# A perceiver layer on one core: halved ones products, expert weights as the moving operand, weight parts off VectorE

## The chip, the core and the metric

The kernel runs on one core of a Trainium2 chip. The metric is the device time of one execution in microseconds (us). A core has a matrix engine (TensorE; PE in the rows, with its weight loads as PEld), VectorE (DVE), ScalarE (ACT), GpSimd (POOL), and SyncE (SP), which issues the transfers. Each engine runs its own list of instructions in order, and a semaphore holds an instruction back until another engine has got far enough.

A matrix product here has a *stationary* operand, which is loaded into TensorE's 128x128 array, and a *moving* operand, which is streamed past it. Products that use only some rows or columns of the array (a *group* of 32 or 64) can run beside others that use the rest. The operands are float32, and each product of such operands leaves two records in the trace, one for each of two passes.

## The reference

Sixteen batches of 64 rows of 256, each with 256 rows of context; three residual blocks, each behind a layer norm:

```python
x = x + cross_attention(layernorm(x), ctx)     # 8 heads, each the difference of two softmaxes
x = x + self_attention(layernorm(x))           # two layers: causal; causal with a window
x = x + experts(layernorm(x))
# cross attention, per head
attn = softmax(q k.T)                          # 16 sub-heads of 16 columns, 256 keys
diff = attn[:, :, 0] - lambda_full * attn[:, :, 1]
attn = normalise(diff @ v) * 0.64 @ Wo.T
# experts: each of 64 slots picks one row of its group of 16
perm  = logits == max(logits over the 16 rows)
sel   = einsum('btd,btes->besd', grouped, perm)
inner = relu(einsum('besd,desf->besf', sel, f1) + bias)      # 256 -> 64 for each slot
out   = einsum('besf,esfd,btes->btd', inner, f2, perm)       # 64 -> 256, back to the rows
```

## The kernel before

The 1024 rows are eight tiles of 128 rows (two batches, or eight expert groups). The work on a tile has five steps. Step 0: norm, queries, keys, values, and the largest scores for the softmax. Step 1: cross attention itself. Steps 2 and 3: cross attention's output and self-attention layers 0 and 1. Step 4: expert logits, choice and `select`. The program is `first_turns()`, then `turn(t0, t1, t2, t3, t4)` for n = 2 to 6, and `last_turns()`. Each turn interleaves step 0 of tile n with step 1 of tile n-1, step 2 of tile n-2 and so on, so that all five steps run side by side in the middle of the run. The order of every engine is written out by hand, as lists of calls with their waits.

Step 1 of a tile has four *parts*, a batch and half of the heads each. For part i, `cross_scores` (L1810, L1817) leaves scores with keys on the partitions; ScalarE's `cross_probs` turns them into probabilities, a tile of 128 by 2 by 512 of which the last axis is two *key chunks* of 256. `cross_values(i, False)` multiplies them with the values, and `cross_values(i, True)` (L1832) with a block of ones, which gives the softmax's sums: 8 products of 128 columns each, four column groups side by side, the two key chunks accumulated.

The experts run in two halves, A (tiles 0 to 3) and B (tiles 4 to 7). For each, four calls of `expand` (L1916) have the weights `f1_w` (128x64) stationary and the selected rows `sel_t` (128x32) moving: 32 products, 64 records each. VectorE adds the bias as it copies the result out of its bank (`inner_biased`, L1218), ScalarE applies the relu (`inner_positive`). Four calls of `contract` (L1927) have the result (64x32) stationary and `f2_w` (64x256) moving: 16 products, 32 records. ScalarE and VectorE copy the results of A out (`slots_out_a`, `slots_out_v`), VectorE turns them into rows (`slots_to_rows`, L1231), `scatter` (L1938) puts them back to their rows, and `combined` (L1235) adds them to x, which is stored. Before, the calls of `expand` and `contract` of A stand among the scores, sums and self-attention of the last tiles; those of B are at the end.

At the start VectorE also splits the key and value weights into two parts, of which the second is what the first leaves (`key_weights` L1101 and L1103, and the end of `centre_values`), since keys, queries and values are computed from two parts each for accuracy. `kept_warm` (L1743) issues small products of zeros where TensorE would else stand idle.

Of the kernel before, what the change touches and what calls it, by code (L numbers as in the profile page):

```python
# [7 lines left out]
F32 = mybir.dt.float32  # L8
# [49 lines left out]
def constants():  # L58
# [34 lines left out]
    "probs0": 2, "scores0": 4, "probs1": 0, "scores1": 6, "probs2": 1, "scores2": 6,  # L93
    "probs3": 2, "scores3": 2, "values_of": 5, "sums": 4, "spread": 6, "cross_out": 0,
# [3 lines left out]
    "xf_t": 1, "logits": 1, "perm_t": 7, "sel0": 0, "sel1": 6, "xn_t": 1,  # L98
# [10 lines left out]
def perceiver_layer(nc, x, ctx_t, xq, xk, xv, xo, lam, norms, gq, kvd_t, kv_up, go, lqkv, lo_w,  # L109
                    ctrl, f1, f2, fbias, const, const_h, out):  # L110
    with ExitStack() as es:
# [101 lines left out]
        inner = [room[:, 2048 + i * 1024:3072 + i * 1024].rearrange("p (j r h g) -> p j r h g", j=4, r=4, h=2) for i in range(2)]  # L213
# [24 lines left out]
        def bc(ap, n):  # L238
# [6 lines left out]
          xk_parts  # L245
          s_hT_mm1 s_hT1 h_sq1 h_rs1 s_qkv_mm1 s_raw1 s_rotc1 s_rots1 s_sq1 s_vbd1 s_ss1 s_rn1 s_rot1 s_qk1
# [3 lines left out]
          s_probs0 s_pv_mm0 s_o20 s_o2T_mm0 s_o2T0 s_wo_mm0 h_second s_xh c_st_mm0 c_probs0 c_pv_mm c_sum_mm  # L250
          c_st_mm1 c_probs1 c_st_mm2 c_probs2 c_st_mm3 c_probs3 c_sums c_other c_own c_z c_att c_zz c_dev2 c_dz
          c_var_mm c_xrstd c_y c_xo_mm c_x2 c_mv c_rstd h_first k_mv k_rstd k_xn k_xnT_mm k_xnT k_q_mm k_qup k_qrest
          k_qhi k_qlo k_ctx_hi k_ctx_lo k_key_mm k_khi k_klo0 k_klo1 k_val_mm0 k_vx0 k_val_mm1 k_vx1 k_max_mm0
          k_nmax0 k_max_mm1 k_nmax1 k_max_mm2 k_nmax2 k_max_mm3 k_nmax3 k_nmparts k_nmT_mm k_nm e_f1_mm e_bi e_re
          e_f2_mm e_cp_a e_cp_v e_t e_px e_sc_mm e_y""".split()
# [41 lines left out]
        def _(sp):  # L297
# [32 lines left out]
            for done, n in enumerate((1, 0, 3, 2, 4, 5, 6, 7)):  # L330
                sp.wait_ge(S["e_y"], done + 1)
                sp.dma_start(out_d[n], x_all[:, n, :]).then_inc(S["y_stored"], 16)
# [4 lines left out]
        def _(pool):  # L337
# [34 lines left out]

            def choice_spread(n):
# [17 lines left out]
            def first_turns():  # L391
                pool.wait_ge(S["k_ctx_hi"], 1)
                ctx_lower()
                pool.wait_ge(S["k_qrest"], 1)
# [5 lines left out]
                pool.wait_ge(S["c_dev2"], 1)  # L400
                spread_and_eps()

            def last_turns():
                pool.wait_ge(S["h_second"], 5)
                x_and_h(4)
                pool.wait_ge(S["k_ctx_hi"], 8)
                ctx_lower()
                pool.wait_ge(S["s_raw1"], 5)
                sines(1)
                pool.wait_ge(S["s_raw0"], 6)  # L410
                sines(0)
                pool.wait_ge(S["k_qrest"], 8)
                queries_lower()
                pool.wait_ge(S["c_dev2"], 7)
                spread_and_eps()
                pool.wait_ge(S["s_xfhi"], 4)
                xf_lower()
                x_and_h(5)
                pool.wait_ge(S["s_raw0"], 7)
                sines(0)  # L420
                sines(1)
# [30 lines left out]
            def turn(t0, t1, t2, t3, t4):  # L452
                if t0 is not None:
                    pool.wait_ge(S["k_ctx_hi"], t0 + 1)
                    ctx_lower()
# [2018 lines left out]
```

## Time and profile before

| | |
|---|---|
| time, median of 3 runs | 320.46 us (319.94 to 321.31) |
| the profiled execution | 320.89 us, of which the span is 319.0 us and 1.89 us lie around it |
| TensorE busy | 289.2 us, 91% of the span |
| VectorE busy | 225.8 us, 71%; in a full turn 24.9 of 30.8 us; from 254 to 271 us more than TensorE |

The span falls into stretches by what TensorE has just finished. From 10 to 42 us the first tile fills the pipeline. From 42 to 188 us there are five turns of 25.4, 28.8 and three times 30.8 us. From 188 to 219 us runs the first stretch of the tail, with step 1 of tile 6; it ends as the first scores of tile 7 begin. Tile 7 then has its step 1 and its layer 0 (to 254 us), the chain of its layer 0 (to 271), of its layer 1 and its choice of experts (to 291), and the experts of B and the stores (to 319).

Times of a stretch are read as busy times of the engines in it. A gap in TensorE's time is idle time that the next instruction spent waiting; the view of waits names the semaphore's producer.

### The profile page before, as it was taken

To read this page: it belongs to the slowest core of one execution; us is meant where nothing else is said; L and a number is where in the kernel's file an instruction comes from. 1 tells how busy PE (TensorE), PEld (TensorE's weight loads), DVE (VectorE), ACT (ScalarE), POOL (GpSimd) and SP (SyncE) were. 2 spreads that over 40 slices of the span, in tenths; PEclk is the share of its full clock that TensorE was granted. 3 is DMA by queue.
4 is the path that set the end of the run, shared out by engine and by line. 5 is a ranking of instruction groups with operands and counts; after the bars stand their busy time and mean duration, and the time that the engine had idled before them with its cause. 6 is when DMAs were issued, how large, how long until landed. Compare 5 with 4: busy or idle time off the path is not lost.

```text
span 319.0 us, 10086 instructions
## 1 busy us (share of the span) xinstructions
PE 289.2 (91%) x4423; PEld 233.1 (73%) x4423; DVE 225.8 (71%) x462; ACT 170.1 (53%) x430; POOL 91.7 (29%) x148
## 2 busy tenths in 40 slices
PE   0689999999999999999999999899999978788935
PEld 0568878787887888787888787788788746465825
DVE  2785664875995998499849894997474699963162
ACT  1236467558547763965495659445844664533100
POOL 1424231325214430533062324301411130436000
PEclk9999999999999999999999999999999999999998
DMA  7999501002001100100020000000064000001002
GB/s 210 323 397 372 180 13 58 2 2 69 2 0 32 38 3 2 68 3 2 0 68 2 2 2 0 6 2 0 2 209 125 2 2 3 0 18 51 4 0 70
DMA packets 14332, 18.72 MB, mean 59 GB/s; under 512 B 1105, under 2 KB 13905, under 8 KB 14033
## 3 DMA queue, kind: packets, MB, share of 16 engines
q1 hardware_dynamic: 14288, 18.08, 17.0%
q8 instruction: 35, 0.57, 0.7%
q14 instruction: 9, 0.07, 0.1%
HBM read 17.02 MB, written 1.05 MB: 57 GB/s over the span
## 4 chain that ended last, share of the span: by engine, by line
PE 77%; DVE 16%; ACT 2%; DMA 2%; issue 2%; SPq 1%; POOL 0%; DVEq 0%; ACTq 0%
PE bank L1754 12%; PE bank L1832 8%; PE bank L1817 8%; PE bank L1762 7%; PE bank L1772 5%; PE bank L1748 5%; PE bank L1916 5%; PE bank L1878 4%; PE bank L1867 4%; DVE nmax L1130 4%; DVE sel_room L1231 3%; PE bank L1810 3%; PE bank L1793 3%; PE bank L1938 2%; PE bank L1782 2%; PE bank L1904 2%
## 5 line engine op out<-in xcount | busy, mean ns | idle before, releaser
L1130 DVE TENSOR_REDUCE nmax<-bank 128x4 f32<-128x1024 f32 x32 | 37.7, 1218 | 6.5 <-PE bank L1793 6.3
L370 POOL TENSOR_TENSOR ctx_lo<-f_w,ctx_hi 128x256 fp32r<-128x256 f32 x32 | 23.2, 754 | 57.9 <-ACT ctx_hi L518 57.9
L356 POOL TENSOR_TENSOR rot_s<-raw,cst 128x160 f32<-128x160 f32 x32 | 20.2, 654 | 27.1 <-ACT raw L542 26.9
L494 ACT ACTIVATE probs<-bank 128x1024 f32<-128x1024 f32 x24 | 24.3, 1014 | 5.3 <-PE bank L1817 4.6
L1754 PE MATMUL bank<-qkv_w,hn_t 128*128 128x384 f32 x64 | 23.2, 491 | 0.5 <-ACT hn_t L527 0.5
L383 POOL TENSOR_TENSOR room<-room 128x256 f32<-128x256 f32 x8 | 5.8, 727 | 60.0 <-ACT room L500 46.5
L363 POOL TENSOR_TENSOR q_lo<-room,cst 128x256 fp32r<-128x256 f32 x32 | 18.8, 617 | 10.3 <-DVE room L1115 10.3
L1817 PE MATMUL bank<-q_hi,k_hi 64*128 64x256 f32 x128 | 20.6, 319 | 0.0
L1772 PE MATMUL bank<-xv_hi,ctx_hi 128*128 128x256 f32 x64 | 19.5, 305 | 0.0
L1193 DVE TENSOR_TENSOR q_bd<-bank,cst 128x1024 f32<-128x1024 f32 x16 | 18.9, 1216 | 0.5 <-PE bank L1748 0.5
L1166 DVE TENSOR_TENSOR rot_c<-raw,cst 128x320 f32<-128x320 f32 x16 | 9.9, 627 | 13.0 <-ACT raw L542 12.9
L1772 PE MATMUL bank<-xv_lo,ctx_hi 128*128 128x256 f32 x64 | 18.1, 282 | 0.0
L1772 PE MATMUL bank<-xv_hi,ctx_lo 128*128 128x256 f32 x64 | 18.0, 281 | 0.0
L1817 PE MATMUL bank<-q_lo,k_hi 64*128 64x256 f32 x128 | 18.0, 278 | 0.0
L1817 PE MATMUL bank<-q_hi,k_lo 64*128 64x256 f32 x128 | 17.9, 277 | 0.0
L1916 PEld LDWEIGHTS bank<-sel_room,f_room 128*64 128x64 f32 x512 | 15.6, 138 | 2.9 <-issue 1.7
L560 ACT COPY hn_t<-bank 128x256 f32<-128x256 f32 x16 | 5.8, 371 | 21.8 <-PE bank L1885 21.8
L1867 PE MATMUL bank<-q_bd,room 64*64 64x256 f32 x256 | 17.5, 380 | 0.0
L1916 PE MATMUL bank<-sel_room,f_room 128*64 128x32 f32 x512 | 16.4, 223 | 0.7 <-ACT sel_room L571 0.7
L1176 DVE TENSOR_REDUCE qk_ss<-turn_r 128x20 f32<-128x320 f32 x16 | 7.7, 480 | 12.1 <-ACT turn_r L545 12.1
L1754 PE MATMUL bank<-o_w,hn_t 128*128 128x256 f32 x64 | 15.9, 380 | 0.4 <-ACT hn_t L560 0.4
L571 ACT COPY sel_room<-bank 128x512 f32<-128x512 f32 x16 | 9.2, 583 | 12.5 <-PE bank L1904 12.4
(161 smaller groups left out, 832.7 us busy)
## 6 DMA issues: line engine op xcount, KB each, us to landing
f_w<-in_ctx_t SPq DMA_DIRECT2D x16, 256.0 KB, 3.0
f_room<-in_f SPq DMA_DIRECT2D x1, 4096.0 KB, 16.0
f_w<-in_f SPq DMA_DIRECT2D x1, 2560.0 KB, 11.2
f_w<-in_f SPq DMA_DIRECT2D x1, 1536.0 KB, 9.1
out<-x_all SPq DMA_DIRECT2D x8, 128.0 KB, 1.9
x_all<-in_x SPq DMA_DIRECT2D x1, 896.0 KB, 9.8
csth<-in_const_h SPq DMA_DIRECT2D x1, 672.0 KB, 7.1
sel_room<-in_lqkv SPq DMA_DIRECT2D x1, 384.0 KB, 6.7
```

The costliest lines, as they stand in the source:

```text
L356: last = g.tensor_tensor(rot_s[l][:, :, to], src[:, :, fr], sin, ALU.mult)
L370: last = g.tensor_tensor(ctx_lo[:, c, s], ctx_s[:, c, s], ctx_hi[:, c, s].bitcast(F32), ALU.subtract)
L494: a.activation(probs[ROOM[f"probs{i}"]][:, :, :], two_banks(f"scores{i}"), ACT.Exp, scale=HD ** -0.5).then_inc(S[f"c_probs{i}"], 1)
L1130: v.tensor_reduce(nmax[:, 4 * i:4 * i + 4], two_banks(f"max{i}").rearrange("p v (a s) -> p (v a) s", a=2), AX, ALU.max, negate=True).then_ ...
L1193: v.tensor_tensor(q_bd[l][:, :, :, :, :].rearrange("p c b j t -> p (c b) j t"), one_bank(f"q_t{l}")[:, 0:D].rearrange("p (u t) -> p u t", ...
L1754: last = mm(dst, lhs_t[:, c, :], w[:, c, :], start=(c == 0), stop=(c == DC - 1))
L1762: last = mm(one_bank(f"keys{m}"), w[:, c, m * P:m * P + P], s[:, c, :], start=(c == 0 and w is xk_hi and s is ctx_hi), stop=(c == DC - 1 a ...
L1772: last = mm(one_bank(f"values{b}")[:, s * D:s * D + D], x_part[:, c, o:o + P], w[:, c, :], start=(c == 0 and x_part is ctx_hi and w is xv_ ...
L1817: last = mm(dst[:, hv, s * SC:s * SC + SC], kk[rows, c, k0:k0 + P], qq[rows, c, b, :, :].rearrange("p j t -> p (j t)"), start=False, stop= ...
L1832: last = mm(dst[32 * r:32 * r + 32, o:o + P], w, pr[:, r // 2, p0:p0 + P], start=(s == 0), stop=(s == SCC - 1))
L1867: last = mm(dst[b * T:b * T + T, hv, c * D:c * D + D], k_t[l][rows, c, b * T:b * T + T], q_bd[l][rows, c, b, :, :].rearrange("p j t -> p ( ...
L1916: last = mm(dst[a * FF:a * FF + FF, (2 * r + h) * 32:(2 * r + h) * 32 + 32], f1_w[:, c, slot * FF:slot * FF + FF], sel_t[part][:, c, at, : ...
```

## The change

1. `halves_summed(i)`: VectorE adds the two key chunks of the probabilities (128x512, both in SBUF), four times per tile. `cross_values(i, True)` then has 4 products in place of 8. Its first wait is on VectorE (`c_half`) in place of ScalarE.
2. `expand` has `sel_t` (128x32) stationary in four column groups and `f1_w` (128x64) moving. The result has the selected rows on the partitions; VectorE turns it (`inner_turned`, 128x256, out of the bank) and adds the bias in SBUF (`inner_biased`). `contract` now has 32 products of 32 rows by 32 columns, moving 256 columns, and its four row groups write to four banks; so each copy out of a bank takes two calls of `contract`. The host lays `f2`, the bias and the controller out to match.
3. The upper parts of key and value weights are made by ScalarE, the lower ones by GpSimd; VectorE keeps the mean and the subtraction.
4. After the presets TensorE runs 70 products of zeros (bf16, 128x128) before it waits for its first constants.
5. The banks of PSUM (`ROOM`) and the order of every engine are written anew. `expand` of A comes behind the first products of tile 7's layer 0, `contract` of A in the stretch of tile 7's layer 1, and `scatter(2)` and `scatter(3)`, which stood before tile 7's last select, behind it.

```diff
+            def halves_summed(i):
+                p = probs[ROOM[f"probs{i}"]]
+                v.tensor_tensor(halves[i % 2], p[:, :, 0:SC], p[:, :, SC:2 * SC], ALU.add).then_inc(S[f"c_half{i}"], 1)
...
+                if summed:
+                    for r in range(4):
+                        last = mm(dst[32 * r:32 * r + 32, o:o + P], ones[:, :], halves[i % 2][:, r // 2, r % 2 * P:r % 2 * P + P],
+                                  start=True, stop=True)
+                    last.then_inc(S["c_sum_mm"], 1)
+                    return
...
+            def inner_turned(part, q):
+                v.transpose(inner[part][:, q, :, :, :].rearrange("p k h g -> p (k h g)"), one_bank(f"f1{'AB'[part]}{q}")[:, 0:4 * FF]).then_inc(S["e_tr"], 1)
...
+            def expand(part, q):
...
+                for k in range(4):
+                    for c in range(DC):
+                        for r in range(4):
+                            slot = 16 * k + 4 * r + q
+                            last = mm(dst[32 * r:32 * r + 32, k * FF:k * FF + FF], sel_t[part][:, c, slot, :],
+                                      f1_w[:, c, slot * FF:slot * FF + FF], start=(c == 0), stop=(c == DC - 1))
...
+            def contract(part, q):
...
+                for h in range(2):
+                    for r in range(4):
+                        for k in range(4):
+                            last = mm(bank[32 * k:32 * k + 32, rooms[r], q % 2 * D:q % 2 * D + D],
+                                      inner[part][32 * r:32 * r + 32, q, k, h, :],
+                                      f2_w[32 * r:32 * r + 32, 8 * q + 2 * k + h, :], start=(h == 0), stop=(h == 1))
...
+            for _ in range(70):
+                mm(one_bank("xn_t")[:, 0:P], nm_parts[:, :], nm_parts[:, :], start=True, stop=True)
```

VectorE in the second half of a full turn, before. `h`, `xf` and `f_w<-x_all` are scaled norms (L1112), `rot_c` and `rot_s` the rotary steps (L1166, L1179), `qk_ss` the sums of squares of queries and keys (L1176), `stats` and `mean_var` a norm's statistics:

```order
L1112 TENSOR_SCALAR h<-x_all,mean_var,rstd 128x256
L1112 TENSOR_SCALAR xf<-x_all,mean_var,rstd 128x256
L1107 BN_STATS stats<-x_all 128x6
L1109 BN_AGGR mean_var<-stats 128x2
L1176 TENSOR_REDUCE qk_ss<-turn_r 128x20
L1166 TENSOR_TENSOR rot_c<-raw,cst 128x320
L1112 TENSOR_SCALAR f_w<-x_all,mean_var,rstd 128x256
L1166 TENSOR_TENSOR rot_c<-raw,cst 128x320
L1179 TENSOR_TENSOR rot_c<-rot_c,rot_s 128x320
```

The same place after:

```order
L1197 TENSOR_TENSOR rot_c<-raw,cst 128x320
L1207 TENSOR_REDUCE qk_ss<-turn_r 128x20
L1134 BN_STATS stats<-x_all 128x6
L1136 BN_AGGR mean_var<-stats 128x2
L1139 TENSOR_SCALAR h<-x_all,mean_var,rstd 128x256
L1147 TENSOR_TENSOR f_w<-room 128x512
L1139 TENSOR_SCALAR xf<-x_all,mean_var,rstd 128x256
L1147 TENSOR_TENSOR f_w<-probs 128x512 x2
L1210 TENSOR_TENSOR rot_c<-rot_c,rot_s 128x320
L1139 TENSOR_SCALAR f_w<-x_all,mean_var,rstd 128x256
```

Among the same steps there now stand three of the turn's four additions of key chunks (L1147; `room` and `probs` are probabilities, `f_w` their sums), two of them ahead of the rotary step L1210 (before, L1179).

TensorE in the tail, before, around the first products of tile 7's layer 0 (`qkv_w`, L1754). `sel_room` and `f_room` at L1916 are `expand`, `f_w` at L1927 `contract`, `turn_r` the turning of queries and keys:

```order
L1748 MATMUL bank<-cst,h 128x128 x2
L1916 MATMUL bank<-sel_room,f_room 64x32 x32
L1927 MATMUL bank<-f_w,room 32x256 x16
L1748 MATMUL bank<-cst,h 128x128 x2
L1754 MATMUL bank<-qkv_w,hn_t 128x384 x2
L1900 MATMUL bank<-cst,perm_m 128x128
L1754 MATMUL bank<-qkv_w,hn_t 128x384 x2
L1927 MATMUL bank<-f_w,room 32x256 x16
L1748 MATMUL bank<-cst,xf 128x128 x2
L1927 MATMUL bank<-f_w,room 32x256 x32
```

The same place after:

```order
L1829 MATMUL bank<-o_w,hn_t 128x256 x4
L1823 MATMUL bank<-cst,h 128x128 x4
L1829 MATMUL bank<-qkv_w,hn_t 128x384 x4
L1996 MATMUL bank<-f_room,sel_room 32x64 x64
L1823 MATMUL bank<-cst,turn_r 128x128 x4
L1996 MATMUL bank<-f_room,sel_room 32x64 x32
L1823 MATMUL bank<-cst,turn_r 128x128 x4
L1996 MATMUL bank<-f_room,sel_room 32x64 x32
```

All four calls of `expand` of A now stand behind both halves of the `qkv_w` products and around the turning of queries and keys, and the calls of `contract` of A have left the place.

VectorE in the stretch of tile 7's layer 1, before. `q_bd` is the queries' copy into blocks (L1193), which the scores wait for; L1231 is `slots_to_rows`:

```order
L1179 TENSOR_TENSOR rot_c<-rot_c,rot_s 128x320
L1182 TENSOR_TENSOR turn_r<-rot_c,qk_rn 128x256
L1186 TENSOR_TENSOR turn_r<-rot_c,qk_rn 128x256
L1193 TENSOR_TENSOR q_bd<-bank,cst 128x1024
L1231 STREAM_TRANSPOSE sel_room<-sel_room 128x32x16x2
L1171 TENSOR_SCALAR v_bd<-raw,hrs 64x4x16 x2
L1239 TENSOR_TENSOR lg<-bank,cst 128x128
```

The same place after:

```order
L1210 TENSOR_TENSOR rot_c<-rot_c,rot_s 128x320
L1255 COPY sel_room<-bank 128x512 x2
L1217 TENSOR_TENSOR turn_r<-rot_c,qk_rn 128x256
L1213 TENSOR_TENSOR turn_r<-rot_c,qk_rn 128x256
L1287 TENSOR_TENSOR perm_bd<-bank,cst 128x512
L1255 COPY sel_room<-bank 128x512 x2
L1224 TENSOR_TENSOR q_bd<-bank,cst 128x1024
L1266 STREAM_TRANSPOSE sel_room<-sel_room 128x32x16x2
```

Four copies out of banks (L1255) now stand ahead of `q_bd`, and two calls of `slots_to_rows` behind it (L1266), where one stood.

## Rows read from the trace of the kernel before

**Rows 1.** The page, part 1: busy time, share, instructions of an engine
```profile
PE 289.2 (91%) x4423; PEld 233.1 (73%) x4423; DVE 225.8 (71%) x462; ACT 170.1 (53%) x430; POOL 91.7 (29%) x148
```

**Rows 2.** The page, part 4: the chain of waits by engine
```profile
PE 77%; DVE 16%; ACT 2%; DMA 2%; issue 2%; SPq 1%; POOL 0%; DVEq 0%; ACTq 0%
```

**Rows 3.** Stretches: bounds, length, busy PE PEld DVE ACT POOL, clock, DMA share
```profile
9.92:16.70 6.78, 6.22 (x19) 5.08 (x20) 5.34 (x9) 1.33 (x3) 3.25 (x6) 1.00 1.11 316
...
41.65:67.00 25.35, 24.29 (x346) 19.68 (x346) 17.61 (x37) 15.16 (x34) 7.24 (x11) 1.00 0.07 23
67.00:95.81 28.81, 28.81 (x413) 23.76 (x414) 22.72 (x46) 18.12 (x46) 9.20 (x14) 1.00 0.06 20
...
126.61:157.38 30.77, 30.76 (x425) 25.28 (x424) 24.87 (x52) 19.98 (x53) 10.27 (x15) 1.00 0.06 19
...
188.17:219.12 30.95, 29.61 (x422) 24.50 (x422) 24.65 (x54) 18.80 (x49) 9.53 (x14) 1.00 0.01 2
219.12:253.59 34.47, 34.47 (x670) 28.54 (x665) 19.99 (x49) 20.10 (x58) 6.89 (x10) 1.00 0.25 78
253.59:270.54 16.95, 14.12 (x235) 9.34 (x233) 16.54 (x31) 9.92 (x29) 3.55 (x5) 1.00 0.01 2
270.54:291.18 20.64, 16.91 (x224) 10.74 (x224) 15.54 (x33) 9.67 (x27) 9.54 (x16) 1.00 0.05 14
291.18:319.00 27.82, 18.68 (x516) 15.54 (x516) 8.23 (x13) 2.74 (x6) 2.79 (x5) 0.94 0.10 31
```

**Rows 4.** The chain of waits in order of time: start us, us, what
```profile
11.14 2.05 PE bank L1782 x8
13.18 4.49 PE bank L1762 x12
...
24.10 0.95 PE bank L1782 x8
...
80.18 2.74 PE bank L1762 x12
```

**Rows 5.** Waits of VectorE from 126 to 157 us: total, times, longest
```profile
DVE qk_ss L1176 <- ACT turn_r L545: 2.9, 1, 2.9
```

**Rows 6.** Timeline of TensorE in that turn
```profile
135.70 0.65 PE L1832 MATMUL bank<-probs,ones 128*32 128x128 f32 x16
136.16 0.62 PE L1832 MATMUL bank<-probs,f_w 128*32 128x128 f32 x16
```

**Rows 7.** Timeline of VectorE in that turn: start us, length us, line, operation
```profile
140.89 0.68 DVE L1252 TENSOR_TENSOR perm_bd<-bank,cst 128x512 fp32r<-128x512 f32 x1
141.49 0.47 DVE L1153 SCALAR_TENSOR_TENSOR att<-room,lam_neg 128x256 f32<-128x256 f32 x1
```

**Rows 8.** Timeline of all engines from 290 us to the end
```profile
297.97 2.06 PE L1916 MATMUL bank<-sel_room,f_room 128*64 128x32 f32 x64
...
299.95 1.09 PE L1927 MATMUL bank<-f_w,room 64*32 64x256 f32 x32
...
300.98 2.06 PE L1916 MATMUL bank<-sel_room,f_room 128*64 128x32 f32 x64
...
305.21 4.64 DVE L1231 STREAM_TRANSPOSE sel_room<-bank 128x1024 f32<-128x1024 f32 x4 [1.70 <-PE bank L1927]
...
310.00 5.46 PE L1938 MATMUL bank<-sel_room,q_bd 128*32 128x128 f32 x128 [4.89 <-DVE sel_room L1231]
```

**Rows 9.** VectorE by form, the whole run: line, tile, shapes, count, busy, mean ns
```profile
L1231 DVE STREAM_TRANSPOSE sel_room<-sel_room 128x1024 f32<-128x1024 f32 x4 | 7.8, 1957 | 0.0
...
L1218 DVE TENSOR_TENSOR room<-bank,fb 128x256 f32<-128x256 f32 x8 | 3.3, 423 | 14.8 <-PE bank L1916 14.8
```

**Rows 10.** Timeline of all engines from the start to 26 us
```profile
1.36 0.56 POOL L346 MEMSET v_bd<- 64x4 f32 x4
...
8.91 2.83 POOL L370 TENSOR_TENSOR ctx_lo<-f_w,ctx_hi 128x256 fp32r<-128x256 f32 x4 [6.99 <-ACT ctx_hi L518]
```

**Rows 11.** TensorE by form, the whole run
```profile
L1743 PE MATMUL bank<-csth 128*128 128x512 bf16 x3 | 1.0, 384 | 0.0
```

More of the change, by code:

```diff
@@ L371, in ctx_lower, with key_weights_lower, value_weights_lower @@
                 last.then_inc(S["k_ctx_lo"], 1)
+            def key_weights_lower():
+                for c in range(DC):
+                    last = g.tensor_tensor(xk_lo[:, c, :], xk_w[:, c, :], xk_hi[:, c, :].bitcast(F32), ALU.subtract)
+                last.then_inc(S["xk_parts"], 1)
+            def value_weights_lower():
+                for c in range(DC):
+                    last = g.tensor_tensor(xv_lo[:, c, :], xv_w[:, c, :], xv_hi[:, c, :].bitcast(F32), ALU.subtract)
+                last.then_inc(S["xv_parts"], 1)
             def choice_spread(n):
@@ L729, in last_turns @@
                 h_log(1)
-                cross_probs(1)
                 act.wait_ge(S["h_first"], 7)
@@ L923, in turn @@
                     log_variance(1, "c_rstd")
+                if t3 is not None:
+                    act.wait_ge(S["s_raw1"], t3 + 1)
+                    qk_squares(1)
+                if t1 is not None:
+                    act.wait_ge(S["c_st_mm"], 4 * t1 + 1)
+                    cross_probs(1)
                 if t4 is not None:
-                    act.wait_ge(S["s_rstd"], 2 * t4 + 1)
                     root(2, "s_rstd")
+                if t3 is not None:
+                    eps_of_h(1)
                 if t2 is not None:
@@ L1005, in turn @@
                     queries_upper()
+                    keys_upper(0)
+                if t1 is not None:
+                    act.wait_ge(S["c_z"], t1 + 1)
+                    eps_term()
                 if t2 is not None:
@@ L1019, in turn @@
                     self_probs(1)
+                if t1 is not None:
+                    act.wait_ge(S["c_att"], t1 + 1)
+                    squared()
                 if t2 is not None:
@@ L1609, in turn @@
             def turn(t0, t1, t2, t3, t4):
+                if t3 is not None:
+                    dve.wait_ge(S["s_wo_mm0"], t3 + 1)
+                    first_residual()
                 if t4 is not None:
@@ L1693, in turn @@
                     q_masked(0)
+                if t3 is not None:
+                    q_masked(1)
                 if t0 is not None:
@@ new lines, in first_turns @@
+                pe.wait_ge(S["k_xnT"], 2)
+                queries()
+                pe.wait_ge(S["k_ctx_lo"], 2)
+                pe.wait_ge(S["c_probs"], 3)
+                keys(1)
+                keys(0)
+                pe.wait_ge(S["k_qhi"], 2)
+                pe.wait_ge(S["k_khi1"], 2)
+                max_scores(3)
+                pe.wait_ge(S["c_half2"], 1)
+                cross_values(2, True)
+                pe.wait_ge(S["k_khi0"], 2)
+                pe.wait_ge(S["k_qrest"], 2)
@@ new lines, in first_turns, with last_turns @@
+                pe.wait_ge(S["k_nmax1"], 2)
+                values(0)
+            def last_turns():
+                pe.wait_ge(S["h_second"], 5)
+                turn_h(1)
+                pe.wait_ge(S["s_sel"], 6)
+                cross_out()
+                turn_maxima()
+                pe.wait_ge(S["s_hT1"], 5)
+                self_qkv(1)
+                pe.wait_ge(S["k_nm"], 7)
+                pe.wait_ge(S["k_qlo"], 7)
+                scores(1)
+                pe.wait_ge(S["c_x2"], 6)
@@ L1980, in first_turns @@
                 scores(0)
-                pe.wait_ge(S["c_probs1"], 1)
+                pe.wait_ge(S["s_raw1"], 5)
                 scores(2)
-                pe.wait_ge(S["k_ctx_lo"], 2)
-                keys(0)
-                pe.wait_ge(S["c_probs2"], 1)
-                keys(1)
+                pe.wait_ge(S["c_probs"], 25)
+                scores(3)
+                pe.wait_ge(S["h_first"], 6)
+                turn_h(0)
+                pe.wait_ge(S["k_xn"], 8)
+                turn_xn()
@@ L2347, in turn @@
-                    turn_choice(t4)
+                    pe.wait_ge(S["s_pbd"], t4 + 1)
+                    pe.wait_ge(S["s_xflo"], t4 + 1)
+                    select(0)
                 if t3 is not None:
                     pe.wait_ge(S["s_qk1"], 2 * t3 + 1)
-                    pe.wait_ge(S["c_sums"], t3 + 3)
-                    turn_k(1)
+                    turn_q(1)
+                if t2 is not None:
+                    pe.wait_ge(S["s_qk0"], 2 * t2 + 2)
+                    turn_q(0)
```

1566 lines of the change are left out of this document (788 added, 778 removed), and 18 rows, old and new, of the table ROOM.

## Prediction, made before the changed kernel was run

> **What bounds the kernel now.** First the page's busy shares: TensorE works 91% of the span [rows 1]. Then the chain of waits, which lies for 77% on TensorE and for 16% on VectorE [rows 2]. A mean hides where the one gives way to the other, so the third view is the stretches [rows 3]. In the last full turns TensorE is busy for all of the turn (30.76 of 30.77 us) and VectorE for 24.87; it is the same from 219 to 254 us. There a microsecond off TensorE can be a microsecond off the time. From 254 to 291 us TensorE is idle for 2.8 and 3.7 us and VectorE is as busy as it: tile 7's chain of layers, which hops between them. In the last stretch TensorE has 18.7 us of work in 27.8. At the start the column of the granted clock reads 1.00, but the durations tell otherwise: the eight products of the queries take 2.05 us for the first tile and 0.95 us for the second, the twelve of the keys 4.49 us against 2.74 in a full turn [rows 4]. The first ratio is about that of the two levels, 1.2 and 2.4 GHz. The last view is VectorE's waits in a turn: of its 5.9 us of idle time one wait, for ScalarE's squares, makes 2.9 [rows 5].
>
> **The ones products.** 16 records of ones start 0.46 us ahead of the next group [rows 6]. Halved, 0.23 us less for each part, 0.92 us for the four parts of a tile. In return VectorE makes four additions of 128x512. An operation of VectorE with 128x512 results starts 0.60 us ahead of the next [rows 7], so 2.4 us for a tile. That one reads a bank and the new one reads only SBUF; I take the same duration. In a turn VectorE would have 24.87 + 2.4 = 27.3 us of work against TensorE's 30.77 - 0.92 = 29.85. There is cover, but 2.6 us of it, where there were 5.9. The new wait also queues more: the ones products wait for VectorE, which stands behind the norms and rotary steps in its list, and behind the ones products TensorE's whole list waits. So I do not take all of 0.92.
>
> **The expert products.** One call of `expand` takes 297.97 to 299.95, 1.98 us, one of `contract` to 300.98, 1.03 us [rows 8]. In the new form four column groups work side by side as for the ones, where 16 records of 128 columns took 0.46 us, so four of them 0.115; with 64 columns half, 0.058 us, and for 64 records 16 x 0.058 = 0.92 us. For `contract`, four row groups by four column groups: 64 records are four rounds of 16, each of 256 columns, 0.23 us: 0.92 us. The bound from above is the smallest mean spacing that these rows show, 0.46/16 = 0.029 us for a record: 64 x 0.029 = 1.84 us for either. The chain of an expert part gets a step longer: VectorE turns the result (128x256), which I put at the 0.42 us of today's `inner_biased` [rows 9], and then adds the bias from SBUF for up to as much again.
>
> **The sum by stretches**, each against the stretch of before.
>
> *Start.* If the products of zeros bring TensorE to the upper clock, queries and keys of tile 0 take 1.10 and 1.75 us less [rows 4]: -2.8. The presets end at 1.9 us [rows 10]. A product of zeros with 512 columns takes 0.33 us [rows 11], so one of 128 about 0.08, doubled at the lower clock 0.17: 70 of them take between 5.8 and 11.6 us and end between 7.7 and 13.5, while the first turning product is ready at 9.92. The late end would cost 3.6 us. I take the early one, since a product's record also holds time in which the next already runs. GpSimd's `ctx_lower`, done at 11.7 [rows 10], still stands ahead of the third key product; the key weights' lower parts, half as many instructions of the same shape, now stand before it, in time that GpSimd waits for the context, and cost nothing as long as they end by 8.9. The value weights' lower parts stand ahead of the queries' lower parts on GpSimd, 1.4 us, whose readers, the first scores, come only behind the largest scores. So the parts moved off VectorE are worth nothing of their own. Bounds -4.5 (the fillers' other gaps go too) to +0.8.
>
> *Turns 2 to 6* (42 to 188 us). Turn 2 is not full for VectorE (17.6 of 25.35 us [rows 3]): -0.9. In each of the four others a saving of 0.92 meets 0.3 to 0.9 of new waits, read by going through VectorE's new order with these durations; the additions stand ahead of the rotary step that queries and keys wait for, and ScalarE's last `cross_probs` of a tile, with its whole queue, now waits for the first addition. I take -0.3 each. Together -2.1, bounds -4.4 (all of it) to 0.
>
> *188 to 254 us.* Two tiles' ones, -1.8; four calls of `expand` leave, -7.9; one of `contract` leaves, -1.0: -10.7 of TensorE's 64.1 busy us. VectorE has 24.65 + 19.99 + 4.8 = 49.4 us there, below the 54.7 that would be left. But the calls of `expand` were also filler for tile 7's chain. The stretch from 188 to 219, without them, shows 1.3 us of TensorE idle [rows 3]; I add as much for the second: -9.5. Bounds -10.7 to -5.9, the latter with VectorE's additions in the chain of step 1 for both tiles, 2 x 2.4.
>
> *254 to 271 us.* TensorE gets four calls of `expand`, 3.7 us, and loses three of `contract`, 3.1. VectorE loses four copies and two row turnings, 4 x 0.60 + 2 x 1.96 = 6.3 us [rows 7, 9], and gains four turnings and four biases, about 2.9. VectorE is 16.5 busy of 16.95 there [rows 3], but most of what goes had been filler between the links of the chain: -0.4, bounds -3.0 to +1.0.
>
> *271 to 291 us.* VectorE gains those copies and turnings, 6.3 us, where it has 5.1 idle. Two copies stand ahead of the queries' blocks, 1.2 us, and a row turning stands ahead of tile 7's last choice, 2.0 us: +3.2. Bounds +1.2 (only the excess, 6.3 - 5.1) to +6.3 (all of it).
>
> *The end.* Four calls of `expand` and four of `contract` save 4 x 1.06 + 4 x 0.11 = 4.7. Two tiles' output products, which stood before tile 7's select, come into it: four tiles' took 5.46 us for 128 records behind an idle stretch [rows 8], so two take 2.7, or half of it at the upper clock; I take 1.7. The turning adds one of 0.42. Its chain of four row turnings (4.64 us, for which TensorE waits 4.89 [rows 8]) is the same. -2.6; bounds -4.0 to 0.
>
> Sum: -2.8 - 2.1 - 9.5 - 0.4 + 3.2 - 2.6 = -14.2. The profiled execution took 320.89 us, 0.4 above the median of 320.46. So **306.7 against the profiled execution and 306.3 against the median.**
>
> **Rivals.** *VectorE becomes the bound of the turn* (slower). Its waits in a turn are for ScalarE and TensorE, and a longer list doesn't shorten a wait for a chain. If all 5.9 us stay, a turn takes 24.87 + 2.4 + 5.9 = 33.2, 2.4 us more. That for turns 3 to 6 is +9.6, the two tiles behind give back 2 x 2.7 of their 9.5 (-4.1), and the stretches behind 254 come out at their upper bounds, +1.0 and +6.3: with -2.8, 0 for turn 2, and -2.6 the sum is +7.4, 327.9. It decides from about 1.3 us more per turn, that is when VectorE's waits do not fall below 4.8: then six tiles lose 1.6 each against my sum, 9.6, and the upper bounds 4.5. For it: the 2.9 us wait on ScalarE [rows 5]. Against it: these waits exist in a turn that TensorE sets, and a later VectorE finds ScalarE already done.
>
> *The narrow products do not run side by side*: 1.84 us for each call. `expand` then loses 0.92 and `contract` 0.92 against my sum. At the end that is 4 x 1.84 = 7.4; of the 7.4 between 254 and 291 us about a third lies on the path, since VectorE's chain covers the rest, 2.4. Sum -4.4: 316.1. For it: no row shows 16 groups at work, and the smallest spacing is 0.029. Against it: the ones ran 4 wide at a streaming speed that shows no floor in the records. The Trainium skill, "TensorE: Matmul & The Clock Gate", Part 1, has the rule that two starts never come closer than about 25 ns, however few columns there are. By that rule 64 records would take an estimated 1.6 us, which lies near this rival; the row of the ones, 0.029 for each record, is in keeping with it and cannot tell it from streaming.
>
> *The zeros don't do what they are for*: the clock falls back before 9.92 us, or they end late. Then the start gives 0, and the time is 309.1; with the late end, 312.7.
>
> **How the numbers follow.** 0.5% of this kernel, 1.6 us, is about what a measurement can tell from no change. My forecast, within 300 to 312, has 0.62. The zeros have 0.12, the narrow products 0.14, VectorE's bound 0.12, of which 0.03 ends within 1.6 us of today's time and 0.09 above. The lower end of the range is my sum with half of the way to the lower bound of each stretch, in their order -0.9, -1.1, -0.6, -1.3, -1.0, -0.7, together -5.6: 300.7, say 300. The upper end takes in the narrow products at 316.1 and leaves out VectorE's bound: 316. Faster 0.88, same 0.03, slower 0.09.
>
> **What would show it.** The steps stand if the trace shows the first keys at about 2.7 us; VectorE's additions at about 0.60 each; full turns of 30.2 to 30.6 us with TensorE near 29.9 busy; a call of `expand` and one of `contract` at about 0.92; tile 7's first layer 0 products ending near 239 (253.59 - 2.8 - 2.1 - 9.5); the select of tile 7 some 12 us ahead of 291; and a last stretch near 25 us. It is wrong if turns are longer than 31 us and VectorE's waits in them stay over 4.8, if the narrow calls take 1.6 or more, or if tile 7's chain behind 254 us grows by more than 6 us.

## The result, and the profile after

The changed kernel takes 317.56 us (median of 20 runs, 315.32 to 319.37), the kernel before 319.96 us (20 runs). The ratio is 0.9919, 95% interval 0.9902 to 0.9936: 0.8% faster, where 306.3 us (300 to 316) was forecast. The profiled execution took 317.98 us, of which 316.2 us are the span.

By the stretches of the forecast, each cut at the same event in both traces (us):

| stretch of before | before | after | change | forecast |
|---|---|---|---|---|
| up to the second tile's turn of maxima, 41.65 | 41.65 | 38.49 | -3.2 | -2.8 |
| turns 2 to 6 | 146.5 | 148.0 | +1.5 | -2.1 |
| 188 to 254, to tile 7's layer 0 products | 65.4 | 58.1 | -7.3 | -9.5 |
| 254 to 271, tile 7's layer 0 | 16.95 | 16.5 | -0.4 | -0.4 |
| 271 to 291, tile 7's layer 1 | 20.64 | 25.6 | +4.9 | +3.2 |
| the end | 27.8 | 29.5 | +1.7 | -2.6 |

The gain at the start came. The turns and the end went the other way, 3.6 and 4.3 us off. The stretch from 188 to 254 us gave 2.2 us less than forecast, and tile 7's layer 1 lost 1.7 us more. First the page's busy time and its chain of waits [rows 1, 2], then stretches of after, which answer to [rows 3]: turn 2, a full turn, and the last four lines of the table.

```profile
PE 287.6 (91%) x4494; PEld 226.3 (72%) x4496; DVE 250.8 (79%) x498; ACT 172.3 (54%) x432; POOL 97.2 (31%) x152
...
PE 52%; DVE 29%; ACT 12%; issue 3%; DMA 1%; SPq 1%
```

```profile
38.49:63.29 24.80, 23.56 (x318) 18.97 (x317) 20.25 (x41) 14.91 (x34) 7.14 (x11) 1.00 0.07 23
...
123.48:154.57 31.09, 30.20 (x395) 24.38 (x393) 27.66 (x56) 19.87 (x52) 10.38 (x15) 1.00 0.06 19
...
186.53:244.62 58.09, 53.94 (x725) 41.49 (x724) 48.48 (x99) 37.86 (x99) 19.47 (x27) 1.00 0.15 47
244.62:261.12 16.50, 15.32 (x393) 11.57 (x392) 13.18 (x31) 9.00 (x26) 2.66 (x5) 1.00 0.01 3
261.12:286.68 25.56, 22.43 (x420) 13.58 (x419) 22.36 (x39) 12.00 (x32) 4.59 (x8) 0.93 0.01 3
286.68:316.20 29.52, 19.73 (x712) 16.23 (x708) 11.17 (x20) 2.64 (x6) 6.59 (x12) 0.88 0.12 38
```

TensorE's share of the chain fell from 77% to 52%, and VectorE's rose from 16% to 29%. In the full turn VectorE is busy for 27.66 of 31.09 us (before 24.87 of 30.77), and TensorE is no longer busy all the time: 30.20 us. In the last two stretches the granted clock is 0.93 and 0.88, where it was 1.00 and 0.94 [rows 3].

The zeros raised the clock in time. Timeline of all engines:

```profile
1.98 5.68 PE L2518 MATMUL bank<-nm_parts 128*128 128x128 bf16 x70 [1.98 <-POOL v_bd L347]
...
10.40 1.13 PE L1857 MATMUL bank<-f_w 128*128 128x128 f32 x8 [0.55 <-ACT f_w L533]
```

The zeros start 0.107 us apart and from 5.4 us on 0.056: the upper clock came while they ran. They end at 7.7 us, ahead of the first turning product, and the first queries take 1.13 us in place of 2.05 [rows 4].

In the full turn, VectorE's additions and, in the second fence, GpSimd's work at that place:

```profile
128.83 1.23 DVE L1147 TENSOR_TENSOR f_w<-room 128x512 f32<-128x512 f32 x1
...
130.71 1.21 DVE L1147 TENSOR_TENSOR f_w<-probs 128x512 f32<-128x512 f32 x1
132.53 0.69 DVE L1147 TENSOR_TENSOR f_w<-probs 128x512 f32<-128x512 f32 x1 [0.62 <-PE bank L1905]
...
134.72 0.68 DVE L1147 TENSOR_TENSOR f_w<-probs 128x512 f32<-128x512 f32 x1
```

```profile
126.71 1.32 POOL L357 TENSOR_TENSOR rot_s<-raw,cst 128x160 f32<-128x160 f32 x2 [8.11 <-ACT raw L563]
128.00 3.38 POOL L371 TENSOR_TENSOR ctx_lo<-f_w,ctx_hi 128x256 fp32r<-128x256 f32 x4
```

Two additions take 0.69 us and two 1.21 to 1.23. The slow two lie beside `ctx_lower` (GpSimd's lower parts of the context, 128.00 to 131.38), the fast two beside nothing, and so in every full turn. The scaling of `xf`, whose operands all lie in SBUF, does the same, 0.81 us against 0.41. Operations that read a bank of PSUM don't: two reductions of 128x1024 take 2.36 us beside GpSimd and 2.35 alone. Not every operation beside GpSimd pays: the scaling of `h`, at 128.50, takes 0.41 us beside GpSimd, and the rotary step that begins at 126.66, 0.05 us ahead of GpSimd's sines, takes its 0.49 us, while the two pieces of the sines take 1.32 us, against 1.01 alone (in e5 below). TensorE's waits in that turn, total us, times, longest, are both for VectorE:

```profile
PE bank L1823 <- DVE xf L1139: 0.4, 1, 0.4
PE bank L1823 <- DVE turn_r L1213: 0.3, 1, 0.3
```

Behind the turns, the expert products on TensorE:

```profile
246.00 1.99 PE L1996 MATMUL bank<-f_room,sel_room 128*32 128x64 f32 x128
...
263.49 1.48 PE L2006 MATMUL bank<-f_w,room 32*32 32x256 f32 x64
...
265.27 3.34 PE L2006 MATMUL bank<-f_w,room 32*32 32x256 f32 x128
```

Two calls of `expand` take 1.8 us up to their last start, four groups every 56 ns: 0.9 us each, as forecast. A call of `contract` takes 1.41 us to the next product, two in a row 3.27, where 0.92 each was forecast and 1.03 stood before [rows 8]. And at the end:

```profile
291.46 0.83 PE L1996 MATMUL bank<-f_room,sel_room 128*32 128x64 f32 x45
...
293.41 0.53 PE L1996 MATMUL bank<-f_room,sel_room 128*32 128x64 f32 x19 [1.11 <-issue]
...
293.86 1.49 PE L2006 MATMUL bank<-f_w,room 32*32 32x256 f32 x64
...
295.29 0.86 PE L1996 MATMUL bank<-f_room,sel_room 128*32 128x64 f32 x45
...
296.96 0.53 PE L1996 MATMUL bank<-f_room,sel_room 128*32 128x64 f32 x19 [0.81 <-issue]
...
297.42 2.59 PE L2006 MATMUL bank<-f_w,room 32*32 32x256 f32 x109
300.41 2.01 PE L2006 MATMUL bank<-f_w,room 32*32 32x256 f32 x83 [0.41 <-issue]
...
302.46 4.64 DVE L1266 STREAM_TRANSPOSE sel_room<-bank 128x1024 f32<-128x1024 f32 x4 [4.03 <-PE bank L2006]
```

A call of 64 records stops after 45 of them, for 1.11 and 0.81 us, put down to nothing that the profile shows. A third such halt, of 0.41 us, lies behind the 109 records of `contract`. So two of the calls of `expand` take 2.4 and 2.1 us here. From the first `expand` of part B to the row turnings it is 13.7 us, where it was 12.1.

### The profile page after: what moved, and what is told of

Same layout as the page of the kernel before. It is cut to its first block, busy times and chain, and to the rows that moved or that the text cites. A ratio compares the mean times of both kernels' runs of the same rounds, so it can differ in the third digit from the quotient of the medians.

```text
span 316.2 us, 10278 instructions
## 1 busy us (share of the span) xinstructions
PE 287.6 (91%) x4494; PEld 226.3 (72%) x4496; DVE 250.8 (79%) x498; ACT 172.3 (54%) x432; POOL 97.2 (31%) x152
## 4 chain that ended last, share of the span: by engine, by line
PE 52%; DVE 29%; ACT 12%; issue 3%; DMA 1%; SPq 1%
PE bank L1829 9%; DVE f_w L1147 6%; PE bank L1959 4%; PE bank L2006 4%; PE bank L1948 4%; PE bank L1837 4%; PE bank L1823 3%; PE bank L2018 3%; PE bank L1868 3%; PE bank L1847 3%; DVE sel_room L1266 3%; DVE v_bd L1202 2%; DVE nmax L1161 2%; PE bank L1857 2%; PE bank L1892 2%
## 5 line engine op out<-in xcount | busy, mean ns | idle before, releaser
L371 POOL TENSOR_TENSOR ctx_lo<-f_w,ctx_hi 128x256 fp32r<-128x256 f32 x32 | 26.8, 867 | 7.5 <-ACT ctx_hi L539 7.5
L1147 DVE TENSOR_TENSOR f_w<-probs 128x512 f32<-128x512 f32 x24 | 19.9, 832 | 6.8 <-PE bank L1905 3.9
L515 ACT ACTIVATE probs<-bank 128x1024 f32<-128x1024 f32 x24 | 24.0, 1027 | 2.1 <-PE bank L1913 1.8
L578 ACT ACTIVATE probs<-bank 128x1024 f32<-128x1024 f32 x16 | 16.4, 1022 | 8.9 <-PE bank L1948 8.6
L1959 PEld LDWEIGHTS bank<-v_bd,probs 128*64 128x64 f32 x512 | 15.7, 138 | 2.7 <-ACT probs L578 1.6
L1959 PE MATMUL bank<-v_bd,probs 128*64 128x34 f32 x512 | 16.7, 225 | 0.9 <-ACT probs L578 0.9
L1829 PE MATMUL bank<-o_w,hn_t 128*128 128x256 f32 x64 | 16.5, 400 | 0.7 <-ACT hn_t L581 0.7
L1829 PEld LDWEIGHTS bank<-qkv_w,hn_t 128*128 128x128 f32 x64 | 11.3, 190 | 6.2 <-issue 0.8
L1905 PE MATMUL bank<-f_w,ones 128*32 128x128 f32 x256 | 13.1, 277 | 2.2 <-DVE f_w L1147 1.8
## 6 DMA issues: line engine op xcount, KB each, us to landing
f_w<-in_f SPq DMA_DIRECT2D x1, 1536.0 KB, 10.7
```

The costliest lines, as they stand in the source:

```text
L371: last = g.tensor_tensor(ctx_lo[:, c, s], ctx_s[:, c, s], ctx_hi[:, c, s].bitcast(F32), ALU.subtract)
L515: a.activation(probs[ROOM[f"probs{i}"]][:, :, :], two_banks(f"scores{i}"), ACT.Exp, scale=HD ** -0.5).then_inc(S["c_probs"], 1)
L1147: v.tensor_tensor(halves[i % 2], p[:, :, 0:SC], p[:, :, SC:2 * SC], ALU.add).then_inc(S[f"c_half{i}"], 1)
L1829: last = mm(dst, lhs_t[:, c, :], w[:, c, :], start=(c == 0), stop=(c == DC - 1))
L1959: last = mm(one_bank(f"self_of{l}")[head % 2 * T:head % 2 * T + T, o:o + RB * (HD + 1)], pr[:, g % 2, p0:p0 + T], v_bd[l][:, g, :, :].rear ...
```

## The experiments

All start from the changed kernel, or from e5, which is the changed kernel with one place of GpSimd's list turned round. Line numbers in their fences are a few on from those of after.

**Part 1 undone.**

```diff
-                v.tensor_tensor(halves[i % 2], p[:, :, 0:SC], p[:, :, SC:2 * SC], ALU.add)
+                v.tensor_tensor(halves[i % 2][:, :, 0:1], p[:, :, 0:1], p[:, :, SC:SC + 1], ALU.add)
-                if summed:
-                    for r in range(4):
-                        last = mm(dst[32 * r:32 * r + 32, o:o + P], ones[:, :], halves[i % 2][:, r // 2, r % 2 * P:r % 2 * P + P],
```

> The changed kernel with its first part undone: the ones products run over both key chunks again (8 for each part), and VectorE's addition is cut to one column, so that every order and nearly every wait stays as it is. Theory A (the additions cost the turns what the ones save, since they make VectorE late): a turn's TensorE work grows by 0.84 us, its new waits of about 0.9 us go, and the time is within 2 us of the changed kernel's, 315.5 to 318.5 us. Rival B (TensorE's work sets the turn, as forecast, and the loss comes from elsewhere): eight tiles at 0.84 us, about 6.7 us more, 324 us.

317.53 us, ratio 0.9909 (0.9886 to 0.9932), the same as the changed kernel. Its full turns are 30.74 us, and TensorE has no wait in them. So in this order the halved products and their additions, with TensorE busy for 30.20 us in place of 30.74, cost 0.35 us in a turn. An addition of two columns that stands beside nothing:

```profile
133.25 0.16 DVE L1148 TENSOR_TENSOR f_w<-probs 128x2 f32<-128x2 f32 x1 [1.04 <-PE bank L1908]
```

**GpSimd later.** The context's lower parts wait for the second addition:

```diff
+                    if t1 is not None:
+                        pool.wait_ge(S["c_half0"], t1 + 1)
                     ctx_lower()
```

> The changed kernel, but GpSimd begins the context's lower parts only when the second of a tile's additions is done, so that no addition of the turns runs beside it. Theory A (two of four additions take 1.21 us in place of 0.69 because GpSimd reads SBUF at the same time, and VectorE's lateness is what TensorE waits for): all additions take 0.69 us, a turn loses up to 1.0 us, six turns 2 to 6 us: 312 to 315.5 us. Rival B (the additions don't matter, or the keys, which wait for the lower parts, become late in their place): no change or up to 1 us per turn more, 317.5 to 323 us.

320.32 us, ratio 0.9998 (0.9976 to 1.002): 2.8 us longer than the changed kernel, turns of 32.07 us. That is in the rival's range, but the cause that it names, late keys, is not what TensorE waits for. VectorE's timeline in a full turn, and TensorE's waits:

```profile
131.02 0.69 DVE L1151 TENSOR_TENSOR f_w<-room 128x512 f32<-128x512 f32 x1
...
131.94 0.69 DVE L1151 TENSOR_TENSOR f_w<-probs 128x512 f32<-128x512 f32 x1
133.73 1.02 DVE L1151 TENSOR_TENSOR f_w<-probs 128x512 f32<-128x512 f32 x1 [1.10 <-PE bank L1909]
134.68 1.01 DVE L1214 TENSOR_TENSOR rot_c<-rot_c,rot_s 128x320 f32<-128x320 f32 x1
...
137.39 1.00 DVE L1151 TENSOR_TENSOR f_w<-probs 128x512 f32<-128x512 f32 x1
```

```profile
PE bank L1827 <- DVE turn_r L1217: 1.1, 1, 1.1
PE bank L1909 <- DVE f_w L1151: 1.0, 1, 1.0
```

The first two additions are now fast. GpSimd's lower parts, 3.5 us, moved to 132.8, and what stands behind them in its list moved too. Now the third addition, a rotary step, a scaling and the fourth addition take 0.8 to 1.0 us: more operations than before, and later in the chain. TensorE waits for those.

**No zeros.** The loop of 70 products is taken out.

> The changed kernel without the 70 products of zeros at the start. If the zeros raised TensorE's clock early and this was worth what the start shows (the first tile's turning of maxima came 3.3 us earlier), the time is about 3 us longer, 320.5 us, and the clock's rise lies near 16 us again. Rival: the start has slack behind it, and the time stays at 317.5 us.

320.83 us, ratio 1.0022 (1.0007 to 1.0038): 3.3 us more. The first queries take 2.05 us again, and the clock rises at 14.5 us. Of the profiled difference, 2.6 us, 1.6 stand at the second tile and 2.0 at the end, where TensorE now halts four times in place of three; tile 7's layer 1, over which the lower clock did not lie here, is 1.0 us shorter. So the traces bear out only a part of the 3.3 us as the clock's gain at the start.

**Contract in twice the products,** each of 128 columns.

```diff
+                for half in range(2):
...
-                                      f2_w[32 * r:32 * r + 32, 8 * q + 2 * k + h, :], start=(h == 0), stop=(h == 1))
+                                          f2_w[32 * r:32 * r + 32, 8 * q + 2 * k + h, cols], start=(h == 0), stop=(h == 1))
```

> The changed kernel with each product of contract cut into two of 128 columns: the same columns stream, with twice the records. Theory C (contract is limited by how fast its instructions come, 22 to 25 ns for each record): a call goes from 1.4 to 1.6 us to 2.8 to 3.2 us, and of eight calls at least the last four and a part of the first four lie on the path: 324 to 329 us. Rival D (contract is limited by its 256 columns): two products of 128 columns take as long as one of 256, and the time stays within 1 us of 317.5 us.

333.56 us, ratio 1.0411 (1.039 to 1.0431): more than either theory. TensorE at the end:

```profile
306.60 0.90 PE L2008 MATMUL bank<-f_w,room 32*32 32x128 f32 x45
308.90 1.91 PE L2008 MATMUL bank<-f_w,room 32*32 32x128 f32 x128 [1.40 <-issue]
312.63 2.83 PE L2008 MATMUL bank<-f_w,room 32*32 32x128 f32 x128 [1.81 <-issue]
```

In the second line 128 records run in 1.9 us, 15 ns each, and then TensorE stands still for 1.8 us. The end takes 37.2 us, 7.6 more for 256 more records that stream nothing more: 30 ns each. Tile 7's layer 1 grew by 7.7 us, for as many. Some of both is the clock, at its lower level for 17.1 us of the end (6.8 in the changed kernel) and 13.7 us of layer 1 (3.4). Even so the time goes with the number of records and not with their columns, as Theory C has it; that it is the coming of the instructions is not shown by this alone.

**GpSimd first.** The lower parts ahead of the sines, which wait for the second addition (and likewise at the one place of the tail where both stand):

```diff
-                if t3 is not None:
-                    pool.wait_ge(S["s_raw1"], t3 + 1)
-                    sines(1)
                 if t0 is not None:
                     pool.wait_ge(S["k_ctx_hi"], t0 + 1)
                     ctx_lower()
+                if t3 is not None:
+                    pool.wait_ge(S["s_raw1"], t3 + 1)
+                    pool.wait_ge(S["c_half0"], t1 + 1)
+                    sines(1)
```

> The changed kernel with GpSimd's list turned round at one place of a turn: the context's lower parts first, and the sines of layer 1 only when the tile's second addition is done. Both then run where VectorE has no operation with two operands in SBUF. Theory A (VectorE's operations with two operands in SBUF take about 1.75 times as long while GpSimd runs, and TensorE waits for the lateness): additions at 0.69 us, turns of 30.2 to 30.6 us in place of 31.1, the time 313 to 316 us. Rival B (the waits of the turn are for the chain of the additions itself, however fast they are): no change, 317 to 318.5 us. Rival C (the sines become late in their turn, as the lower parts did when they were moved): 318.5 to 321 us.

313.47 us, ratio 0.9794 (0.9768 to 0.9819): 4.1 us less than the changed kernel, and the fastest of all. VectorE and GpSimd in a full turn, and the turn and the stretch to tile 7's layer 0:

```profile
128.75 0.68 DVE L1150 TENSOR_TENSOR f_w<-room 128x512 f32<-128x512 f32 x1
...
129.68 0.68 DVE L1150 TENSOR_TENSOR f_w<-probs 128x512 f32<-128x512 f32 x1
131.31 0.74 DVE L1150 TENSOR_TENSOR f_w<-probs 128x512 f32<-128x512 f32 x1 [0.95 <-PE bank L1908]
...
133.54 0.68 DVE L1150 TENSOR_TENSOR f_w<-probs 128x512 f32<-128x512 f32 x1
```

```profile
125.61 3.07 POOL L371 TENSOR_TENSOR ctx_lo<-f_w,ctx_hi 128x256 fp32r<-128x256 f32 x4 [7.23 <-ACT ctx_hi L542]
130.50 1.01 POOL L357 TENSOR_TENSOR rot_s<-raw,cst 128x160 f32<-128x160 f32 x2 [1.82 <-DVE f_w L1150]
```

```profile
123.25:153.37 30.12, 29.77 (x395) 24.45 (x392) 26.69 (x56) 19.87 (x52) 9.81 (x15) 1.00 0.06 19
184.33:241.39 57.06, 53.87 (x724) 41.49 (x723) 46.96 (x99) 37.72 (x99) 18.33 (x27) 1.00 0.15 48
```

All four additions take about 0.7 us. The lower parts now run beside a norm's statistics and one rotary step, which pays for it (0.96 us in place of 0.49). The turn is 30.12 us, 0.65 less than before. Turns 2 to 6 together take 144.7 us: -1.8 against before, where the forecast had -2.1.

**Contract halved.** Of each slot's 64 inner columns only 32 are used.

```diff
-                for h in range(2):
...
+                                  f2_w[32 * r:32 * r + 32, 8 * q + 2 * k, :], start=True, stop=True)
```

> The changed kernel in which contract leaves out the second 32 of the 64 inner columns of each slot: half of its products, 32 records a call, for its time alone. Theory C (contract's instructions come too slowly, and its calls stand on the path in tile 7's layer 1 and at the end): each call is 0.7 to 0.8 us shorter, nearly all eight on the path, and fewer gaps at the end: 310 to 312.5 us, with the stretch of tile 7's layer 1 about 3 us shorter. Rival D (contract costs its streaming alone, 0.43 us of 0.86, and VectorE's copies and turnings set that stretch): that stretch is unchanged and the end 1.7 us shorter, 315.5 us.

313.89 us, ratio 0.9803 (0.9776 to 0.9829). Tile 7's layer 1 and the end:

```profile
261.69:286.91 25.22, 20.51 (x293) 11.65 (x291) 22.14 (x39) 11.88 (x32) 4.58 (x8) 0.86 0.01 2
286.91:312.16 25.25, 15.81 (x584) 13.05 (x580) 11.18 (x20) 2.64 (x6) 6.60 (x12) 0.93 0.14 44
```

The end is 4.3 us shorter. Of that, 1.0 us is the last output product, 5.32 us in place of 6.32, over which the lower clock lay for a shorter time; the other 3.3 us are 26 ns for each of 128 records, nearer to Theory C than to the 1.7 us that streaming would have given. The other stretch is 0.3 us shorter, as Rival D has it. There TensorE, done earlier, waits 1.3 us for VectorE's copy out of a bank of `contract` and 0.7 us for a relu, and the lower clock lay in it for 6.8 us, against 3.4 in the changed kernel. So neither theory holds for both, and for layer 1 the clock leaves it open.

**Two additions.** Only parts 2 and 3 are added by VectorE.

> The changed kernel with VectorE's additions for parts 2 and 3 of a tile only; for parts 0 and 1, whose additions run beside GpSimd, the ones products take both key chunks (their additions are cut to one column). Theory A: TensorE's work is 0.42 us below that without any addition, where a turn took 30.74 us with no wait of TensorE, and VectorE has 2.4 us less than in the changed kernel: turns of 30.3 to 30.5 us, the time 313.5 to 316 us. Rival B (a turn without additions is no shorter for being shorter on TensorE, something else holds it at 30.7): 316.5 to 318 us.

316.93 us, ratio 0.9898 (0.9873 to 0.9924), and turns of 30.74: Theory A missed. Its timeline of VectorE shows why:

```profile
129.52 0.70 DVE L1149 TENSOR_TENSOR f_w<-room 128x2 f32<-128x2 f32 x1
...
132.68 0.69 DVE L1149 TENSOR_TENSOR f_w<-probs 128x512 f32<-128x512 f32 x1 [1.04 <-PE bank L1915]
```

An addition cut to two columns takes 0.70 us beside GpSimd, as long as a whole one elsewhere, where it takes 0.16 alone (the line in e1). So cutting the additions had not taken away what they pay beside GpSimd, here or in e1. That is some 0.5 us for an operation, whatever its size: 0.16 to 0.70 for 2 columns, 0.41 to 0.81 for the scaling of 256, 0.69 to 1.21 for 512.

**128 small products,** of 32 by one column, once at the end of e5 and once in a full turn of it.

```diff
+                for _ in range(128):
+                    mm(bank[0:32, 2, 511:512], nm_parts[:, 0:32], nm_parts[:, 0:1], start=True, stop=True)
```

> The kernel of e5_gpsimd_first with 128 products of 32 columns by one column, of zeros, put into TensorE's list between the second call of expand of part B and the output product behind it. They stream next to nothing, but each is two more instructions. Theory C (at the end TensorE waits for its instructions, which come in blocks of 16 KB some 3.4 to 4 us apart, 128 records to a block): one more block, 3 to 4 us more, 316.5 to 317.5 us. Rival D (a product costs its issue and its columns alone, 7 to 16 ns as in the calls of expand): 0.9 to 2 us more, 314.4 to 315.5 us.

> The kernel of e5_gpsimd_first with the same 128 small products put into a full turn (that of tile 6's first step), where TensorE has no wait and runs some 395 records in 30 us. Theory C (blocks of instructions are late only where TensorE runs through them faster than they come): the same products cost 0.9 to 2 us here, 314.4 to 315.5 us. Rival D (any further instruction costs the same everywhere): as much as in the run with the products at the end.

317.94 us, ratio 0.9937 (0.9916 to 0.9958), and 316.16 us, ratio 0.9871 (0.9845 to 0.9896). Against e5 that is 4.5 and 2.7 us more. By the stretches of the profiled executions both cost the same: the end grew by 4.0 us against e5, the turn by 4.1; but the second's profiled execution, 317.59 us, is the slowest of its four. In each the clock fell to its lower level for 3.4 us at that place, and the first has a gap of 0.7 us among the products. In the turn there is no gap (the tile's view: first and last start):

```profile
L2445 PE MATMUL bank<-nm_parts x128: 163/163/167, 164.1 to 167.3; 128*32 128x1 bf16 x128
```

128 products in 3.2 us are 25 ns each, though they stream one column. So the 0.9 to 2 us of Theory C in a turn missed; Rival D, the same price at both places, holds by the stretches and not by the medians. These products share one column group, so they say nothing on groups side by side, and the pair does not tell a late instruction from a slow one.

## Why the prediction was wrong

Three steps failed: the price of an addition, the price of a call of `contract`, and tile 7's layer 1, where the calls of `contract` were put at nothing.

**The start** came to -3.2 us against -2.8, in part by luck. The forecast gave all of it to the zeros and nothing to the parts moved off VectorE. Without the zeros (e3) the second tile's turn of maxima begins at 40.13 us: 1.6 us behind the changed kernel, and still 1.5 us ahead of the kernel before. So about half came with the moved parts and the new order, which no run tells apart. The split is rough, as this place lies between 38.5 and 39.6 us in the runs that kept the zeros.

**The additions.** The step that failed is "I take the same duration": 0.60 us for an addition, from an operation that reads a bank. An addition has both operands in SBUF, and two of four ran beside GpSimd at 1.21 us, 1.1 us more for each full turn. e5 shows it: with only GpSimd's list changed, turns 2 to 6 come to -1.8, near the forecast's -2.1, and the stretch behind them gives 1.0 us back. The trace of before had the row that would have told, the view of the rotary step's line (shortest, median and longest ns):

```profile
L1179 DVE TENSOR_TENSOR rot_c<-rot_c,rot_s x16: 476/493/1019, 50.7 to 275.1; 128x320 f32<-128x320 f32 x16
```

The 476 ns were alone, the 1019 beside GpSimd. The Trainium skill, "GPSIMD Engine Reference", section 8, says the same: GpSimd shares its SBUF interfaces with VectorE and contends with VectorE's instructions that have two SBUF inputs. The rows agree with 0.69 against 1.21 us, and a rule that speaks against this change was there to be weighed.

**The first rival,** VectorE as the bound of the turn, did not come as priced. VectorE's idle time fell to 3.4 us a turn (31.09 - 27.66), below the 4.8 at which it was to decide, and the turn was 0.3 us longer, not 2.4. Its direction was nearer than the forecast's.

**The expert products.** `expand` was right where it did not halt: 0.9 us. `contract` was the term that was mis-sized: 0.92 us was "four rounds of 16", and measured are 1.41 alone and 1.63 in a row. Rounds of 16 do run side by side (in e4 starts come 15 ns apart), so the reason given for the rival of the narrow products was wrong and its direction right, for `contract` only. By e4 and e6 a record costs 26 to 30 ns at the end, whatever it streams.

The halts there keep step with TensorE's instructions. The DMA records of the traces have one transfer of 16 KB of instructions for every 128 records of products (35 for 4494). In the changed kernel the three halts of the end stand 128 records apart: 19 + 64 + 45 and 19 + 109 in the fence above. They end 1.24, 1.30 and 1.37 us after such a transfer has landed. It is the same in the other runs of this order, each with its halts at another place of the list: 1.2 to 1.6 us behind a landing. From the end of one halt to that of the next 128 records on it is 3.4 to 4.1 us, 27 to 32 ns a record. So TensorE waits there for instructions, as far as traces can tell; no run changes the transfers alone.

In the changed kernel the halts leave TensorE idle for 2.3 us at the end. The four calls of `contract` take 6.1 us up to their last start, 0.4 of it a halt, where 3.7 was put. The last output product takes 6.32 us in place of 5.46 [rows 8], with the clock at its lower level through most of it. With 1.9 us for the two halted calls of `expand` these come to some 5 us, where 4.3 were missed; other places of the stretch gave a part back.

**254 to 271 us** held at -0.4, with VectorE's work 3.4 us smaller, as summed, and TensorE's 1.2 larger, where 0.6 was put. No run tests why the two came to so little.

**271 to 291 us.** The mechanism forecast, VectorE's copies ahead of the queries' blocks, is half of it. From tile 7's turned rows to its turned queries it takes 9.65 us, 4.1 more than before, and the chain of waits lies for 6.2 us of that on four calls of `contract`, which the sum for this stretch did not have:

```profile
263.52 1.45 PE bank L2006 x60
...
265.34 1.87 PE bank L2006 x69
...
267.21 1.40 PE bank L2006 x52
...
268.87 1.44 PE bank L2006 x61
```

e6 takes those down and the copies come late in their place. In the profiled execution, the clock was at its lower level for 3.4 us there; e5, where it was not, has 24.9 us. So some +4.2 of the +4.9 is the order's own.

**188 to 254 us.** TensorE's work fell by 10.1 us, where 10.7 was put, and it is idle for 4.1 us, where I had put 2.5. 1.0 us of the 2.2 missing was GpSimd (e5). That the rest of the idle time is what `expand` had filled fits, and no run separates it.

## What to carry to other kernels

Work moved onto another engine is priced by an operation with its operands in the same memories, once alone and once beside each engine that may work on that memory at the time, and the engines' lists are then laid side by side for the place where it will run. When a turn is full on one engine and nearly full on the next, one line in a third engine's order can be worth more than the change itself: here 4.1 us against the change's 2.4. Products cut into smaller pieces are to be priced by their number as well as by their columns, above all where many come in a row.

## What the runs showed of the hardware

- Beside GpSimd's additions and products an operation of VectorE with its operands in SBUF mostly took 0.4 to 0.5 us more: 0.69 to 1.21 for an addition of 128x512, 0.16 to 0.70 for one of 128x2, 0.41 to 0.81 for a scaling of 128x256. Operations that read PSUM were not slowed (2.36 us for two reductions of 128x1024, 2.35 alone), nor was a rotary step that began 0.05 us ahead of GpSimd's (0.49 us). The Trainium skill, "SBUF — State Buffer", in the section on the two sides of SBUF, has a lock that the first of the two engines holds for its whole instruction; a price that does not grow with the size fits that, and no run shows the lock itself.
- Products in four column groups start 14 ns apart on the mean (`expand`), and with 16 groups 15 ns (e4, within one run of 128); 128 small products in one group start 25 ns apart. The Trainium skill, "TensorE: Matmul & The Clock Gate", Part 1, has about 25 ns as the least distance of two starts, and Part 3 about 4 ns from one tile to the next where their places in the array differ. The one group agrees with the first; side by side the starts come closer than 25 ns, as the second has it, but over a whole call 14 to 15 ns and not 4 were measured.
- 70 small products of zeros from 2.0 to 7.7 us brought TensorE to its upper level at 5.4 us, where it had come at 16.7.
- TensorE halted for 0.4 to 1.8 us in dense runs of small products, 128 records apart, and each time went on 1.2 to 1.6 us after 16 KB of instructions had landed. In a full turn, where 128 records take some 10 us, it did not halt so.
